# A two-layer cross-attention kernel: key splits, mask conversions, one norm, the values' bias and the query transfers are placed elsewhere

### What does this kernel compute?

```python
x = x + _L0_xattn_ref(_layernorm(x, axis=-1), ctx_1024, mask_BxSxS2_bf1, ...)
x = x + _L0_ffn_ref(_layernorm(x, axis=-1), ...)
x = x + _L1_xattn_ref(_layernorm(x, axis=-1), ctx_1024, ctx_1024, mask_Bx1xSxS2_ik1, ...)
x = x + _L1_ffn_ref(_layernorm(x, axis=-1), ...)
```

```python
k_act = jnp.square(jax.nn.relu(k))          # L0 feed-forward
...
qh = _split_heads(q @ wQ_w.T + wQ_b)        # L1 attention
kh = _split_heads(k @ wK_w.T + wK_b)
vh = _split_heads(v @ wV_w.T + wV_b)
scores = jnp.einsum('bhsd,bhtd->bhst', qh, kh) / math.sqrt(D_K)
scores = jnp.where(mask == 0, jnp.float32(-1000000000.0), scores)
attn = jax.nn.softmax(scores, axis=-1)
out = jnp.einsum('bhst,bhtd->bhsd', attn, vh)
out = out.transpose(0, 2, 1, 3).reshape(q.shape[0], -1, D_MODEL)
return out @ wO_w.T + wO_b
```

### What does the change do?

The output bias becomes bO + bV·wO: TensorE makes the product once (job "bo"), VectorE adds it, and the values are copied to SBUF by ScalarE with no bias. ScalarE also squares the feed-forward's keys. GpSimd splits the keys of batch 2 after the first query parts are made, and those of batch 3 at unit (1, 3). One mask conversion by key and two by query are placed in units (2, 3), (3, 2) and (3, 3). The norm scaling "n3" of batch 1 stands between the first maxima 1 and 2. On SyncE the query rows are issued ahead of the wait for the query parts, the queries of batches 0 and 1 before the key stores of batches 2 and 3, and the keys of batches 2 and 3 come back after that.

```diff
-EARLY_AT = {..., "n2": 7, "fm": 8, "n3": 12, "l2T": 8}
-LATE_AT = {"k2": 9, "V": 4, ..., "v0_": 2, ...}
+EARLY_AT = {..., "n2": 7, "fm": 8, "l2T": 8}
+LATE_AT = {"V": 4, ..., "v0_": 1, ...}
-EARLY0 = beside0(EARLY_AT, {2: [("mix", 0)]})
-LATE0 = beside0(LATE_AT, {5: [("c1k", 0)], 7: [("c1", 0)], 9: [("c1k", 1)], 10: [("c1", 1)], 13: [("c1k", 2), ("c1", 2)],
-                          14: [("c1k", 3), ("c1", 3)]})
+EARLY0 = beside0(EARLY_AT, {2: [("mix", 0)], 12: [("n3", 0)]})
+LATE0 = beside0(LATE_AT, {5: [("c1k", 0)], 7: [("c1", 0)], 9: [("c1k", 1)], 10: [("c1", 1)], 13: [("c1k", 2)], 6: [("bo", 0)]})
+NORM_AMID_FIRST = {2: ("n3", 1)}
+KEYS_SPLIT_AT = {(1, 3): 3}
 BESIDE1 = {
-    (2, 1): [("Q", 2)], (2, 2): [("rr", 3)],
-    (3, 0): [("parts", 2)], (3, 1): [("kk", 3)],
-    (4, 0): [("k2", 3)], (4, 1): [("fm", 3)], (4, 2): [("vv", 3)],
+    (2, 1): [("Q", 2)], (2, 2): [("rr", 3)], (2, 3): [("c1", 2)],
+    (3, 0): [("parts", 2)], (3, 1): [("kk", 3)], (3, 2): [("c1k", 3)], (3, 3): [("c1", 3)],
+    (4, 1): [("fm", 3)], (4, 2): [("vv", 3)],
...
 # SyncE
             keys_back(1)
-            keys_out(2)
             masks_straight(0)
             masks_straight(1)
             arrived(sp, f"S{N0 - 1}")
             sp.wait_ge(m0_conv, TILES - QT)
+            query_rows(0)
             queries_out(0)
+            keys_out(2)
+            masks_straight(2)
+
+            arrived(sp, f"PV{B - 1}")
+            query_rows(1)
+            queries_out(1)
             keys_out(3)
-
+            masks_straight(3)
             sp.wait_ge(m1_conv, B)
-            masks_straight(2)
-            masks_straight(3)
             keys_back(2)
-            arrived(sp, f"PV{B - 1}")
-            queries_out(1)
-            sp.wait_ge(m1k_conv, B)
             keys_back(3)
-            queries_out(2)
-            queries_out(3)
+            for b in range(2, B):
+                query_rows(b)
+                queries_out(b)
...
 # GpSimd
+            output_bias(0)
+            pool.wait_ge(q_split, 1)
             split_keys(2)
-            output_bias(0)
             inverse_root("s2", 2)
             inverse_root("s3", 1)
-            split_keys(3)
             output_bias(1)
...
 # ScalarE
                     emptied(a.activation(kact, half(job), ACT.Relu), job)
+                    copied(act, job)
+                    a.activation(kact, kact, ACT.Square).then_inc(kact_done, 1)
+                if kind == "V":
+                    arrived(act, job)
+                    act.wait_ge(vones, 1)
+                    emptied(a.activation(v1[:, b * KT:(b + 1) * KT, :, 0:D1], bank(job).rearrange("p (t h d) -> p t h d", t=KT, h=H1),
+                                         ACT.Copy), job)
...
 # VectorE
-                if kind == "V":
+                if kind == "bo":
                     arrived(dve, job)
-                    emptied(v.tensor_tensor(v1[:, b * KT:(b + 1) * KT, :, 0:D1], ...
+                    emptied(v.tensor_tensor(W("bO"), W("bO"), bank(job)[:, 0:D], ALU.add), job)
-                if kind == "k2":
-                    copied(dve, f"kk{b}")
-                    v.tensor_tensor(kact, kact, kact, ALU.mult).then_inc(kact_done, 1)
...
                 for n in range(*FIRST_Q.get(u, (0, 0))):
+                    if n in NORM_AMID_FIRST:
+                        beside(*NORM_AMID_FIRST[n])
                     first_maximum(n)
...
 # TensorE
+                if kind == "bo":
+                    pe.wait_ge(w_in, 16)
+                    filled(m.matmul(bank(job)[:, 0:D], W("bV"), W("wO"), start=True, stop=True), job)
```

More of the change, by code:

```diff
@@ L78 @@
 PLACE = {name: "A" for name in ("lnT", "q", "PV", "l2T", "rr", "vv", "l3T", "wO", "nT", "lg")}
-PLACE |= {name: "M" for name in ("k0_", "wo", "kk", "fm", "oT", "pos", "Q")}
+PLACE |= {name: "M" for name in ("k0_", "wo", "kk", "fm", "oT", "pos", "Q", "bo")}
 PLACE |= {name: "T" for name in ("v0_", "K", "V")}
@@ L82 @@
 AHEAD = 2
-EARLY_AT = {"Q": 13, "parts": 13, "n0": -7, "q": -5, "k0_": -5, "PV": 5, "kk": 9, "wo": 6, "s2": 6, "n2": 7, "fm": 8, "n3": 12, "l2T": 8}
-LATE_AT = {"k2": 9, "V": 4, "l3T": 12, "s0": -8, "rr": 9, "lnT": -6, "v0_": 2, "vv": 11, "s3": 11, "K": 3}
+EARLY_AT = {"Q": 13, "parts": 13, "n0": -7, "q": -5, "k0_": -5, "PV": 5, "kk": 9, "wo": 6, "s2": 6, "n2": 7, "fm": 8, "l2T": 8}
+LATE_AT = {"V": 4, "l3T": 12, "s0": -8, "rr": 9, "lnT": -6, "v0_": 1, "vv": 11, "s3": 11, "K": 3}
 def beside0(offsets, extra):
@@ L408, in keys_back, with query_rows, queries_out @@
                              .broadcast_to([SPLIT * D1, SPLIT, H1 * SK])).then_inc(k_in[b], 16)
-            def queries_out(b):
+            def query_rows(b):
                 sp.dma_start(q_raw[0:MROWS, b * 2048:(b + 1) * 2048].rearrange("p (u n) -> p u n", u=2),
                              sel_d[MROWS:2 * MROWS, :].unsqueeze(1).broadcast_to([MROWS, 2, 1024])).then_inc(q_in[b], 16)
+            def queries_out(b):
                 sp.wait_ge(q_split, b + 1)
@@ L529, in output_bias @@
             def output_bias(b):
-                pool.wait_ge(w_in, 16)
+                copied(pool, "bo0")
                 pool.wait_ge(ln3_done, b + 1)
@@ L620, in _ @@
                         beside(kind, b)
+                    if (u, j) in KEYS_SPLIT_AT:
+                        split_keys(KEYS_SPLIT_AT[u, j])
             def step(s, par, there):
@@ L1064, in _ @@
             masked_min(1)
-            dve.wait_ge(vones, 1)
             for u in range(SLOTS):
@@ L1500 @@
         "bQ": by_dim(a["L1_xattn_wQ_b"].reshape(1, D)).T, "bK": by_dim(a["L1_xattn_wK_b"].reshape(1, D)).T,
-        "bV": np.broadcast_to(a["L1_xattn_wV_b"], (P, D)), "bO": np.broadcast_to(a["L1_xattn_wO_b"], (P, D)),
+        "bV": np.broadcast_to(col(a["L1_xattn_wV_b"]), (D, P)), "bO": np.broadcast_to(a["L1_xattn_wO_b"], (P, D)),
     }
```

### What does the profiler show before the change?

One profiled execution on the slowest core, in us unless ns is written; L12 is line 12 of the kernel. 1 busy time (PEld: TensorE's weight loads), 2 busy tenths in 40 slices (PEclk: granted clock), 3 DMA queues, 4 the chain that ended last, 5 costly groups with the idle time before them and its releaser, 6 DMA issues.

```text
span 282.5 us, 5735 instructions
## 1 busy us (share of the span) xinstructions
PE 244.8 (87%) x1920; PEld 127.8 (45%) x1920; DVE 187.5 (66%) x662; ACT 164.9 (58%) x305; POOL 105.2 (37%) x124
## 2 busy tenths in 40 slices
PE   0899999778498999999999999999998789979991
PEld 0345667546353445444543444444443335546650
DVE  3182674976999676888788987869785136735440
ACT  1157583524226578777888787897767733334540
POOL 2550865341701440011530141411244642577633
PEclk9999999979998599999999999999997999999998
DMA  6991274533066469952000799932104693279400
GB/s 175 402 425 63 63 175 113 139 97 111 11 167 146 123 154 295 276 142 90 0 2 1 226 365 404 297 92 76 40 2 141 223 370 94 63 251 401 151 21 8
DMA packets 21451, 45.15 MB, mean 160 GB/s; under 512 B 1798, under 2 KB 16525, under 8 KB 20464
## 3 DMA queue, kind: packets, MB, share of 16 engines
q1 hardware_dynamic: 9936, 31.11, 34.0%
q10 hardware_dynamic: 9824, 10.00, 13.0%
q0 software_dynamic: 1664, 3.69, 3.8%
HBM read 30.85 MB, written 13.93 MB: 159 GB/s over the span
## 4 chain that ended last, share of the span: by engine, by line
PE 42%; DVE 10%; issue 7%; ACT 6%; POOL 2%; DMA 2%; POOLq 0%; DVEq 0%
PE banks L1366 8%; PE banks L1352 8%; PE banks L1277 8%; DVE scores_unused L1028 6%; PE banks L1415 5%; ACT p_region L746 4%; PE banks L1347 3%; PE banks L1443 2%; PE banks L1142 2%; DMA q_region<-binned_dram,mask_bias 2%; PE banks L1148 1%; POOL out_dram L634 1%; PE banks L1432 1%; PE banks L1425 1%; ACT banks L756 1%
## 5 line engine op out<-in xcount | busy, mean ns | idle before, releaser
L1028 DVE CUSTOM_DVE_ANT_0 scores_unused<-banks,mask_bias 128x512 bf16<-128x512 f32 x128 | 82.5, 687 | 17.6 <-PE banks L1277 16.7
L746 ACT ACTIVATE p_region<-banks 128x1024 f32<-128x1024 f32 x64 | 65.4, 1022 | 30.2 <-PE banks L1352 29.8
L1277 PE MATMUL banks<-k_region,q_region 80*128 80x512 bf16 x128 | 42.5, 398 | 5.8 <-DVE max L1028 3.7
L1352 PE MATMUL banks<-q_region,k_region 80*128 80x256 bf16 x256 | 40.5, 283 | 0.1
L595 POOL COPY q_region<-q_region 8x768 bf16<-8x768 bf16 x16 | 13.0, 814 | 69.6 <-ACT q_region L730 69.6
L1366 PE MATMUL banks<-p_region,values 128*9 128x256 f32 x512 | 35.1, 395 | 0.0
L756 ACT ACTIVATE banks<-mask_bias_by_key 128x1024 f32<-128x1024 bf16 x32 | 32.9, 1027 | 1.5
L501 POOL TENSOR_TENSOR ln_rstd<-ln_var_eps,minus_half 128x2 f32<-128x2 f32 x16 | 12.2, 764 | 57.1 <-DVE ln_var_eps L828 57.1
L1352 PEld LDWEIGHTS banks<-q_region,k_region 80*128 80x128 bf16 x256 | 22.7, 100 | 16.1 <-issue 9.2
L1415 PE MATMUL banks<-k_region,q_region 128*64 x64 | 22.3, 464 | 1.5 <-ACT q_region L770 1.1
L1277 PEld LDWEIGHTS banks<-k_region,q_region 80*128 80x128 bf16 x128 | 11.0, 100 | 25.4 <-DVE max L1028 14.2
(11 more groups left out here) (151 smaller groups left out, 448.8 us busy)
## 6 DMA issues: line engine op xcount, KB each, us to landing
binned_dram<-ctx_region ACTq DMA_DIRECT2D x2, 4626.0 KB, 25.9
k_region<-experts_dram SPq DMA_DIRECT2D x17, 544.0 KB, 4.8
k_region<-k_parts_dram SPq DMA_DIRECT2D x4, 1152.0 KB
k_region<-experts_dram SPq DMA_DIRECT2D x1, 3808.0 KB, 19.6
q_region<-q_parts_dram SPq DMA_DIRECT2D x12, 192.0 KB
k_region<-mask1k_dram SPq DMA_DIRECT2D x1, 2048.0 KB, 11.6
k_region<-mask_dram SPq DMA_DIRECT2D x1, 2048.0 KB, 16.0
k_parts_dram<-q_region SPq DMA_DIRECT2D x4, 384.0 KB, 2.6
```

What stands on the lines that cost most here:

```text
L746: a.activation(pt[:, u % 2, j, :, :].rearrange("p (c t) q -> p c (t q)", c=2), ps[:, c:c + 2, :], ACT.Exp, scale=float(D1) ** -0.5).then_i ...
L1028: return v.tensor_tensor_reduce(out=junk[:, q, :], in0=scores, in1=m1b[:, QT * (u // 4) + q, :], scale=1.0, scalar=-3e38, op0=ALU.add, op1 ...
L1277: return m.matmul(out, qst[0:R, (u * GH + j) * SQ + q * P:(u * GH + j) * SQ + (q + 1) * P], kst[0:R, (u * GH + j) * SK:(u * GH + j + 1) * ...
L1352: last = m.matmul(ps[:, first + c, t * SQ:(t + 1) * SQ], kst[0:R, k:k + P], qst[0:R, (u * GH + j) * SQ:(u * GH + j + 1) * SQ], start=False ...
```

### What were the times without the change?

| | before |
|---|---|
| median of 3 runs | 286.74 us (283.89 to 290.11) |
| profiled execution, its time | 284.54 us |
| its span | 282.5 us |
| busy: TensorE, VectorE, ScalarE, GpSimd | 244.8, 187.5, 164.9, 105.2 us |
| 70 to 85 us: TensorE, VectorE, ScalarE busy | 10.74, 13.75, 3.46 of 15 us |
| 85 to 96 us: TensorE, VectorE busy; granted clock | 9.77, 9.64 of 11 us; 0.70 |
| 113 to 130 us: TensorE, VectorE busy | 16.53, 13.74 of 17 us |
| TensorE's query product placed at unit (2, 1); at unit (6, 1) | 109.92 us; 144.98 us |

### What was expected?

VectorE was taken to set the pace at the hand-over, about 54 to 97 us. Gain 3.7 less 1.5 us is 2.2 us net, plus an estimated 1 us from the clock: 283.5 us predicted, range 279 to 288.

### Faster or slower?

New time over old: 1.032, so slower.

The changed kernel took 294.26 us (median of 10 runs, 291.5 to 296.86) against 285.31 us for the kernel before (median of 10 runs), a ratio of 1.032 with a 95% interval of 1.028 to 1.037. It is slower, by about 9 us. The profiled execution took 292.13 us, its span is 290.2 us.

A forecast was written before the change was run, and what follows sets the result against it.

The forecast's parts named there:

- 1.5 us given back: Units 2 and 3 and unit (6, 2): about 0.5 us for mask conversions on VectorE plus 1.0 us for batch 2's queries.
- The wait for batch 2's queries: Unit (6, 2): queries behind two key returns arrive at 143 us or later, just when wanted; loss put at 1.0 us.
- The strongest way to the other side: Unit (6, 2): background bin fill slows both key returns, TensorE stands some 8 us, kernel takes 291 us.
- The gain at the hand-over: About 54 to 97 us: 1.4 us off VectorE, 1.0 + 0.8 from moved key splits, perhaps 0.5 from first query transfer; 3.7 together.
- The mask conversions on VectorE in units 2 and 3: Units 2 and 3: moved mask conversions lie on an already fairly full VectorE, costing about 0.5 us.
- The clock from 85 to 96 us: TensorE, 85 to 96 us, clock 0.70: a fuller TensorE may keep more of its clock, gaining an estimated 1 us.

### Why was the prediction wrong?

The prediction was 283.5 us, range 279 to 288; the kernel took 294.26 us. It forecast 3.7 us gained at the hand-over from the first layer to the second attention, 1.5 us given back, and about 1 us returned by the clock. Of the 10.8 us between forecast and measurement, 7.4 are one wait, put at 1.0 us, which cost 8.44 with the slow clock behind it; the rest is about the size of the hand-over gain that did not arrive.

**The main cause of the measured outcome** is one wait of TensorE at unit (6, 2), and the slow clock behind it: batch 2's query parts stand behind two key returns on SyncE's queue, and those returns wait for a mask conversion that the change moved to unit (3, 3). That order and that place are both new with the change. TensorE stood for 4.86 us, then worked at half clock (0.50 from 150 to 159 us, where the kernel before has 1.00); the stretch between ScalarE's two copies of unit outputs around the wait grew from 8.51 to 16.95 us. With batch 2's queries put between the two key returns, and nothing else altered, the gap closed, the stretch was 8.51 us again, and the kernel took 287.32 us, a ratio of 1.010 to the kernel before instead of 1.032. With only the three conversions put back in slots 13 and 14 it took 287.34 us, a ratio of 1.007. It takes both moves together to make the wait.

Point by point:

- *The wait for batch 2's queries, put at 1.0 us: the step that failed.* The prediction named the wait and the place, and its own sum, a conversion near 119 us plus 24 us, came to 143 us, "just when" unit (6, 2) wants the queries. The conversion in fact ended at 123.04 us, and from there to the first scores it took 26.9 us: 3.3 us until the query parts were issued, 16.9 us behind both returns, 6.65 us until the data was used. A sum with no slack in it was priced as if half of it would not happen. The wait measured 4.86 us.
- *The clock behind a gap was left out of that price.* Another 3.6 us fell in the stretch behind the gap, with TensorE busy all the time at a clock of 0.50. The Trainium skill, in "TensorE: Matmul & The Clock Gate", section "What's actually happening", says that TensorE's clock drops to half after idleness and that activity releases it. The trace agrees, with 0.50 behind the 4.86 us gap and 1.00 in the same window once the gap is gone.
- *The strongest way to the other side (some 8 us at unit (6, 2), 291 us).* Place and size came true, 8.44 us, but not by its condition. It had the fill of the bins (4626 KB, issued by ScalarE) slow the key returns. In the changed kernel the fill landed at about 123.6 us, when the returns had just begun, and with the fill issued two units sooner TensorE still waited 4.29 us and the kernel took 293.58 us. So place and size came out right by luck, for another reason than the one given. The key returns by themselves are enough: the query parts waited 11.1 us behind one and 16.5 to 16.9 us behind two. With the conversions put back the fill did run beside both returns, and the wait was 16.9 us again. The Trainium skill, in "DMA: Bandwidth & Descriptors", section "Queues, rings and completion order", says that each DMA engine takes up the descriptors of one issuing engine's row in ring order; the trace agrees, as the waits grow with what was issued ahead on SyncE, 11.1 us for one return and 16.9 us for two.
- *The gain at the hand-over, put at 3.7 us.* Part of the mechanism was right: the norm pairs took 0.60 us and not 1.59 and 1.44, and TensorE's wait for the second fell from 2.33 to 0.97 us. But the thirteenth maximum of the second attention started at 86.01 us, against 85.94 us before: nothing arrived there. Taking the three mask conversions out of the slots gave next to nothing: with them put back it started at 86.28 us. What was never priced was the product that folds the bias. It waited 1.00 us for a PSUM place that was still full, and the transposes some slots on came 2.0 us late (43.01 for 41.03 us). With the product made two slots sooner, alone, that maximum started at 84.67 us, 1.3 us sooner, about a third of the forecast; but by TensorE's product at unit (2, 1) this had gone again (108.67 us, against 108.73 us in the changed kernel), and the kernel took 291.58 us. With that and the query order both mended it took 284.55 us, a ratio of 0.999 (0.994 to 1.004), so no gain on the kernel before was found even then. How much of the time the late product costs stays open: the medians say 2 to 3 us, the intervals of the runs with and without it overlap, and the traces show nothing of it at unit (2, 1).
- *The mask conversions on VectorE in units 2 and 3, put at 0.5 us.* Right in sign and size, and a run separates it. From TensorE's product at unit (2, 1) to that at unit (6, 1) the kernel before took 35.06 us and the changed one 35.66 us. With the conversions put back alone it took 35.05 us; in four other runs that leave them late, 35.66 or 35.67 us. They cost 0.6 us.
- *The clock from 85 to 96 us, put at 1 us of gain.* The granted clock there was 0.78 and not 0.70, and the product at unit (2, 1) started 1.1 us sooner (108.73 for 109.85 us, by the timelines). The runs do not bear out that the clock made this lead. With the bias product alone made sooner the clock there was 0.66 and the product started at 108.67 us; with batch 2's queries between the key returns, an edit that acts only after 124 us, it was 0.84 and 110.14 us, with no lead at all. Where the 1.1 us came from stays open.

### What carries over to other kernels?

When a transfer is moved behind another on the same queue, add up issue, everything ahead of it, and the landing, from the real end of the wait that releases it, and set that against the moment of need; if the two times meet, count a stall and the slow clock that follows it, not a fraction. With either the release or the queue's order put back, this kernel stayed within about 1% of the kernel before; both together cost 8 us, so price such parts as a pair. A small product slipped into an engine's stream can hold it up for as long as its buffer's last reader is late (1.00 us here, for a product of 0.49 us). And a gain at one place counts only if it is still there further on: the 1.3 us at the hand-over were gone by unit (2, 1).

### What was not expected of the hardware?

A single gap of 4.86 us cost TensorE 3.6 us more behind it, so the gap's price was 1.7 times its length (8.44 / 4.86). Two other runs that kept a gap, of 4.29 and 5.02 us, paid 8.23 and 8.84 us by the same two copies (16.74 and 17.35 us apart, where 8.51 is usual), 1.9 and 1.8 times. And a small transfer can wait long: the query parts, 192 KB, waited 16.9 us behind two returns of 1152 KB, whether a fill of 4626 KB ran beside those returns or had all but landed before them.
